# A 12-layer decoder kernel: statistics of the residual taken as it is written, and the loads of two stages awaited apart

## What was changed

A helper `measure` takes statistics of the tiles of `x_res` that have just been added to, into two tiles that last over all stages. The adding code of L0a, L0x, L1a, L1x, L1f, L2x, L3a and L3x calls it for the row before, ahead of the work on the next row, and once more at the end of the stage for the last tiles. The stage behind each (L0x, L0f, L1x, L1f, L2a, L2f, L3x, L3f) takes no statistics of its own, and ScalarE makes the factors of all 16 tiles at once. L1a, L2x and L3a still measure at their start. In the routed stages the gate is loaded first and awaited by itself before the logits; the other constants are awaited behind them. The load of the L1f weights goes from the normalisation of L1x to its row 1 in the queue of SyncE, with a wait ahead of the quantisation.

```diff
@@ -112,6 +112,8 @@
         self.ident = sb("ident", [P, P])
+        self.tile_stats, self.mean_var = sb("tile_stats", [P, NT, 6]), sb("mean_var", [P, NT, 2])
+        self.measured = False
         self.scattered = ctx.enter_context(nc.semaphore("rows_scattered"))
@@ -146,6 +148,21 @@
+def measure(c, vec, ch, ts):
+
+    for t in ts:
+        last = vec.bn_stats(c.tile_stats[:, t, :], c.x[:, t, :])
+    ch.link(last)
+    for t in ts:
+        last = vec.bn_aggr(c.mean_var[:, t, :], c.tile_stats[:, t, :])
+    ch.link(last)
+
+
+def take_measured(c):
+    measured, c.measured = c.measured, False
+    return measured
+
+
 def transpose_tokens(c, tag, src, dstT):
@@ -182,10 +199,11 @@
         sb = c.tiles(stack, tag)
-        stats = sb("stats", [P, NT, 6])
-        mv = sb("mv", [P, NT, 2])
+        measured = take_measured(c)
+        stats, mv = c.tile_stats, c.mean_var
         rstd = sb("rstd", [P, NT, 3])
         floor = sb("floor", [P, 1])
+        roots = 1 if measured else NBLK
         var_scale, var_floor = (1.0 + eps, eps * eps) if twice else (1.0, eps)
@@ -204,7 +222,7 @@
                 for n in range(NBLK + 1):
-                    if n < NBLK:
+                    if n < NBLK and not measured:
                         for t in range(4 * n, 4 * n + 4):
@@ -214,7 +232,7 @@
                         continue
-                    dve.wait_ge(sig("rstd"), n)
+                    dve.wait_ge(sig("rstd"), min(n, roots))
                     if dst is None and n >= 3:
@@ -245,8 +263,9 @@
                 def root(n):
-                    ts = slice(4 * n, 4 * n + 4)
-                    act.wait_ge(sig("mean_var"), n + 1)
+                    ts = slice(NT // roots * n, NT // roots * (n + 1))
+                    if not measured:
+                        act.wait_ge(sig("mean_var"), n + 1)
                     nc.scalar.activation(rstd[:, ts, 1], mv[:, ts, 1], ACT.Ln, bias=floor[:, 0:1], scale=var_scale).then_inc(sig("log_var"), 1)
@@ -255,21 +274,21 @@
                 act.wait_ge(sig("floor"), 1)
-                root(0)
-                root(1)
+                for n in range(min(2, roots)):
+                    root(n)
                 if dstT is None:
-                    for n in range(2, NBLK):
+                    for n in range(2, roots):
                         root(n)
                     for n in range(NBLK):
-                        if n + 2 < NBLK:
+                        if n + 2 < roots:
                             root(n + 2)
                     for n in range(NBLK):
-                        if also is None and 2 <= n + 1 < NBLK:
+                        if also is None and 2 <= n + 1 < roots:
                             root(n + 1)
...
@@ -331,7 +352,7 @@
         T_FIRST = KD * NBLK * (2 if context else 1)
-        pairs = [(gate[:], w[f"{tag}_gate"]), (iota[:], w["iota64"][:, 0:S]), (tri[:], w["tri_strict_ones"]),
+        pairs = [(iota[:], w["iota64"][:, 0:S]), (tri[:], w["tri_strict_ones"]),
                  (row_ids[:], w["row_ids"][:, 0:top, :]), (spare_ids[:], w["spare_ids"][:, 0:S])]
@@ -377,6 +398,7 @@
             def _(sp):
+                sp.dma_start(gate[:], w[f"{tag}_gate"]).then_inc(sig("gate_loaded"), 16)
                 for to, come_from in pairs:
@@ -489,7 +511,6 @@
-                pe.wait_ge(sig("loaded_sp"), 16 * len(pairs))
                 for n in range(NBLK + 1):
@@ -498,6 +519,8 @@
                             t_ring.fill(last)
+                    if n == 1:
+                        pe.wait_ge(sig("gate_loaded"), 16)
                     if n:
@@ -505,6 +528,7 @@
                 pe.wait_ge(sig("tri16"), 1)
+                pe.wait_ge(sig("loaded_sp"), 16 * len(pairs))
                 if shared:
...
@@ -716,18 +741,16 @@
                 for n in range(NBLK + 1):
-                    if n < NBLK:
-                        ts = range(4 * n, 4 * n + 4)
-                        for t in ts:
-                            last = v.bn_stats(stats[:, t, :], c.x[:, t, :])
-                        ch.link(last)
-                        for t in ts:
-                            last = v.bn_aggr(mv[:, t, :], stats[:, t, :])
-                        ch.link(last)
-                        v.tensor_scalar_add(rstd[:, 4 * n:4 * n + 4, 0], mv[:, 4 * n:4 * n + 4, 1], 1e-5).then_inc(sig("var_eps"), 1)
+                    if n < roots:
+                        if roots > 1:
+                            measure(c, v, ch, range(4 * n, 4 * n + 4))
+                        ts = slice(PER_ROOT * n, PER_ROOT * (n + 1))
+                        v.tensor_scalar_add(rstd[:, ts, 0], mv[:, ts, 1], 1e-5).then_inc(sig("var_eps"), 1)
+                    if 1 <= n <= roots:
+                        dve.wait_ge(sig("std"), n)
+                        ts = slice(PER_ROOT * (n - 1), PER_ROOT * n)
+                        ch.link(v.reciprocal(rstd[:, ts, 2], rstd[:, ts, 1]))
                     if n:
-                        dve.wait_ge(sig("std"), n)
-                        ch.link(v.reciprocal(rstd[:, 4 * n - 4:4 * n, 2], rstd[:, 4 * n - 4:4 * n, 1]))
                         for t in range(4 * n - 4, 4 * n):
@@ -1128,7 +1151,6 @@
             block_scale, block_inv = sb("block_scale", [P, 48]), sb("block_inv", [P, 48])
-            pairs += [(c.weights[:, i].rearrange("p (a b) -> p a b", b=w[f"L1f_{n}"].shape[2]), w[f"L1f_{n}"]) for i, n in enumerate(BY_BLOCKS)]
         if kind == "latent":
@@ -1191,6 +1213,10 @@
                         sp.dma_start(mask[r % 2][:], w["mask_pairs"][r]).then_inc(sig(f"mask{r % 2}"), 16)
+                    if c.weights is not None and r == 1:
+                        for i, n_ in enumerate(BY_BLOCKS):
+                            to = c.weights[:, i].rearrange("p (a b) -> p a b", b=w[f"L1f_{n_}"].shape[2])
+                            sp.dma_start(to, w[f"L1f_{n_}"]).then_inc(sig("next_weights"), 16)
                     if kind == "latent":
@@ -1526,6 +1552,9 @@
+                    if r:
+                        dve.wait_ge(sig("added"), r)
+                        measure(c, vec, ch, range(TB * (r - 1), TB * r))
                     xr = c.x[:, r * TB:(r + 1) * TB, :]
@@ -1537,8 +1566,6 @@
                         dve.wait_ge(sig("projected"), r + 1)
-                        if r:
-                            dve.wait_ge(sig("added"), r)
                         vec.tensor_tensor(y[:], proj, rowwise(bo), ALU.add).then_inc(sig("out_read"), 1)
@@ -1547,6 +1574,7 @@
                     wide = lambda t: t[:].unsqueeze(2).to_broadcast([P, 48, 32])
+                    dve.wait_ge(sig("next_weights"), 16 * len(BY_BLOCKS))
                     if k:
@@ -1608,6 +1636,9 @@
                 output(ROWS - 1)
+                dve.wait_ge(sig("added"), ROWS)
+                measure(c, vec, ch, range(NT - TB, NT))
+        c.measured = True
         sig.clear()
@@ -1713,6 +1744,9 @@
                         r, t = items[i]
+                        if i >= 2:
+                            dve.wait_ge(sig("added"), i - 1)
+                            measure(c, vec, ch, range(i - 2, i - 1))
                         bank = o_ring.take(dve)
...
@@ -1990,6 +2028,9 @@
                 def add(q):
+                    if q:
+                        dve.wait_ge(sig("y_added"), q)
+                        measure(c, vec, ch, range(2 * q - 2, 2 * q))
                     dve.wait_ge(sig("y"), q + 1)
...
@@ -2022,7 +2066,8 @@
         first, second = window[:, 0], window[:, 1]
-        stats, mv, rstd, floor = sb("stats", [P, NT, 6]), sb("mv", [P, NT, 2]), sb("rstd", [P, NT, 2]), sb("floor", [P, 1])
+        mv, rstd, floor = c.mean_var, sb("rstd", [P, NT, 2]), sb("floor", [P, 1])
+        roots = 1 if take_measured(c) else NBLK
         xn = [sb(f"xn{i}", [P, 4, D]) for i in range(2)]
@@ -2061,15 +2106,11 @@
                 for n in range(NBLK + 1):
-                    if n < NBLK:
-                        for t in range(4 * n, 4 * n + 4):
-                            last = vec.bn_stats(stats[:, t, :], c.x[:, t, :])
-                        ch.link(last)
-                        for t in range(4 * n, 4 * n + 4):
-                            last = vec.bn_aggr(mv[:, t, :], stats[:, t, :])
-                        last.then_inc(sig("mean_var"), 1)
+                    if n < NBLK and roots > 1:
+                        measure(c, vec, ch, range(4 * n, 4 * n + 4))
+                        vec.sem_inc(sig("mean_var"), 1)
                     if n:
-                        dve.wait_ge(sig("rstd"), n)
+                        dve.wait_ge(sig("rstd"), min(n, roots))
                         if n >= 3:
...
@@ -2323,7 +2368,7 @@
                     xr = c.x[:, r * TB:(r + 1) * TB, :]
-                    vec.tensor_tensor(xr, xr, res[:], ALU.add)
+                    vec.tensor_tensor(xr, xr, res[:], ALU.add).then_inc(sig("added"), 1)
...
@@ -2632,9 +2682,10 @@
                     def add(r):
-                        bank = d_ring.take(dve)
                         if r:
```

(32 more changed lines are left out.)

## The computation

```python
def _layernorm(x, axis=-1, eps=1e-05):
    m = jnp.mean(x, axis=axis, keepdims=True)
    v = jnp.var(x, axis=axis, keepdims=True)
    return (x - m) / jnp.sqrt(v + eps)
...
x = x + part(_layernorm(x), ...)     # twelve times, in sketch
```

## Where the time went without the edit

| | us |
|---|---|
| median of 3 runs | 3429.82 (3428.99 to 3434.86) |
| the profiled execution's own time | 3435.59 |
| its span | 3434.0 |
| PE busy | 2872.3 (84%) |
| VectorE (DVE) busy | 1905.0 (55%) |
| ScalarE (ACT) busy | 1691.4 (49%) |
| GpSimd (POOL) busy | 543.9 (16%) |

### Profiler output for the unedited kernel

One profiled execution on the slowest core, in us unless ns is written; L12 is line 12 of the kernel. 1 busy time (PEld: TensorE's weight loads), 2 busy tenths in 40 slices (PEclk: granted clock), 3 DMA queues, 4 the chain that ended last, 5 costly groups with the idle time before them and its releaser, 6 DMA issues. The chain is left out here.

```text
span 3434.0 us, 56018 instructions
## 1 busy us (share of the span) xinstructions
PE 2872.3 (84%) x19677; PEld 2103.5 (61%) x19677; DVE 1905.0 (55%) x4956; ACT 1691.4 (49%) x3782; POOL 543.9 (16%) x530
## 2 busy tenths in 40 slices
PE   6999999999978788578789875567998969996897
PEld 5777777777667567456556532455794545554685
DVE  6776777667557523677756647556013754334233
ACT  6676666666554222367667737333333335554221
POOL 2111011101123142100000000001110013333422
PEclk8999999999989799889999988767998989998898
DMA  3111111111100268400100000062993010001386
GB/s 129 47 38 37 38 47 38 38 38 38 38 24 2 87 212 299 140 1 2 43 17 11 2 1 0 1 106 99 337 341 121 1 54 26 26 26 62 132 284 206
DMA packets 143173, 273.48 MB, mean 80 GB/s; under 512 B 50576, under 2 KB 105104, under 8 KB 138032
## 3 DMA queue, kind: packets, MB, share of 16 engines
q1 hardware_dynamic: 126544, 237.60, 21.5%
q0 software_dynamic: 8688, 23.78, 1.9%
q10 hardware_dynamic: 7664, 8.51, 0.8%
HBM read 222.11 MB, written 47.74 MB: 79 GB/s over the span
## 5 line engine op out<-in xcount | busy, mean ns | idle before, releaser
L3019 ACT ACTIVATE L0a_ex<-bank,L0a_nb 128x128 f32<-128x128 f32 x512 | 145.2, 367 | 126.9 <-PE bank L2948 126.3
L1438 POOL TENSOR_TENSOR L3x_p<-L3x_p,L3x_rsum 128x512 f32<-128x512 f32 x128 | 130.6, 1040 | 415.4 <-DVE L3x_rsum L1509 415.4
L3285 DVE TENSOR_TENSOR L0a_ru<-bank,L0a_um 128x512 f32<-128x512 f32 x128 | 88.1, 688 | 179.0 <-PE bank L2940 164.6
L1491 DVE CUSTOM_DVE_ANT_0 L3x_s<-bank,L3x_bias 128x512 f32<-128x512 f32 x128 | 87.1, 681 | 177.4 <-PE bank L1263 177.4
L3276 DVE SCALAR_TENSOR_TENSOR L0a_xf<-L0a_xc,L0a_conv,L0a_xf 128x256 f32<-128x256 f32 x432 | 178.7, 481 | 9.2 <-ACT L0a_xf L3081 7.7
L3197 POOL TENSOR_TENSOR L0a_sum_sq<-L0a_sum_sq,L0a_sq 128x512 f32<-128x512 f32 x56 | 73.1, 1305 | 698.9 <-ACT L0a_sq L3116 698.9
L2862 PE MATMUL bank<-x_feat,L0a_wx 128*128 128x256 f32 x576 | 138.3, 392 | 4.1 <-ACT L0a_xc L3068 4.1
L2948 PE MATMUL bank<-L0a_ru,L0a_vm 128*128 128x512 f32 x256 | 137.8, 621 | 0.0
L2905 PE MATMUL bank<-x_feat,L0a_wz 128*128 128x256 f32 x512 | 118.4, 382 | 8.5 <-DVE L0a_yacc L3376 6.2
L1491 DVE CUSTOM_DVE_ANT_0 L1x_s<-bank,L1x_bias 128x256 f32<-128x256 f32 x256 | 94.3, 418 | 54.2 <-PE bank L1263 45.2
L2862 PEld LDWEIGHTS bank<-x_feat,L0a_wx 128*128 128x128 f32 x576 | 108.6, 195 | 25.3 <-issue 7.0
(11 more groups left out here) (707 smaller groups left out, 7438.6 us busy)
## 6 DMA issues: line engine op xcount, KB each, us to landing
L2f_wt<-in_L2f_w SPq DMA_DIRECT2D x23, 2180.0 KB, 10.4
L0f_wt<-in_L0f_w SPq DMA_DIRECT2D x39, 898.0 KB, 6.2
L3f_wt<-in_L3f_w SPq DMA_DIRECT2D x39, 768.0 KB, 5.2
L0a_wx<-in_L0a_wx SPq DMA_DIRECT2D x72, 256.0 KB, 3.1
L0a_wz<-in_L0a_wz SPq DMA_DIRECT2D x32, 512.0 KB, 4.2
L2a_band<-conv_taps SPq DMA_DIRECT2D x4, 2048.0 KB, 21.9
context_keys_values<-L2f_zeros ACTq DMA_DIRECT2D x32, 256.0 KB, 4.0
L0f_xs<-rows_by_expert SPq DMA_DIRECT2D x39, 128.5 KB, 3.5
```

The lines of the kernel that those rows point to most:

```text
L1438: nc.gpsimd.tensor_tensor(p_, p_, rsum[g // n % 2][:, g % n, :].to_broadcast([P, NK]), ALU.mult).then_inc(sig("divided"), 1)
L1491: ins = vec.tensor_tensor_reduce(out=s[:, at:at + nk], in0=bank[:, at:at + nk], in1=bias[r % 2][:, e, :], scale=-scale, scalar=3e38, op0=A ...
L3019: last = a(ex[g % 3][:, j, b * P:(b + 1) * P], bank[:, at:at + P], ACT.Exp, bias=nb[r % 2][:, b, h:h + 1])
L3285: rv.empty(vec.tensor_tensor(ru[g % 2][:], bank[:].rearrange("p (j t) -> p j t", j=2), um[:].unsqueeze(1).to_broadcast([P, 2, T]), ALU.mult))
```

## Measured

Change in run time: -0.23%.

The changed kernel takes 3424.85 us (median of 20 runs, 3415.3 to 3435.62), the kernel before 3431.26 us (20 runs, 3427.19 to 3438.51) beside it: a ratio of 0.9977, 95% interval 0.9969 to 0.9985, so about 8 us less by the ratio (the two medians lie 6.4 us apart). The profiled execution of the changed kernel has a span of 3423.5 us, 10.5 less than that of the kernel before; that one had come out 4.3 us above the median of its kernel, so the spans show the gain somewhat too large.

A forecast was written before the change was run, and what follows sets the result against it. TensorE was taken to wait at stage starts for normalised rows or loads and be mostly busy inside. 17 + 14 - 9 - 11 gave 11 us less: 3418 us, range 3403 to 3433.

The forecast's parts named there:

- the shorter starts: Stage starts without statistics: 17 us from five plain starts plus 14 us from L0f and L3f.
- the measurements: Added VectorE statistics: 9 us charged at eight stage ends and 11 us inside the stages.
- Plain starts, 3.4 us each: L1x, L1f, L2a, L2f, L3x: first transpose 1.6 us earlier, four TensorE-bound blocks without gaps; 3.4 us each, 17 us.
- L0x gains nothing: Start of L0x: no gain, since TensorE turns the context first.
- The loads of L0f and L3f, 14 us with the statistics: L0f and L3f starts: with only the gate awaited, normalisation sets the start, some 7.9 and 6.5 us earlier; 14 us.
- Stage ends, 1.1 us each: Eight stage ends: a last measurement of two tiles costs about 1.1 us each, 9 us against the gain.
- 11 us inside the stages: Inside stages, 1.1 us measurements seven more times each: most hides in VectorE's idle time, 11 us charged over all stages.
- The forecast way to the other side: All stages: most of the measurements' 60 us exposed ahead of TensorE's work; with 35 us exposed, 3443 us; slower 0.08.

## Afterwards

### Why the prediction was right, and which of its terms were not

The direction and the size were right: forecast were 11 us less, and about 8 came (ratio 0.9977, 0.9969 to 0.9985). But the sum came out closer than its terms, and that was luck: the shorter starts were worth some 38 us and not 31, the measurements cost 30 us and not 20, and the two errors offset each other.

**The main cause.** The change removes statistics and a wait for loads from the start of stages where nothing hides them, and it puts statistics into the stages and at their ends, where part of them is exposed. With all measurements left out (so that the output is wrong) and the starts as changed, the kernel took 0.9890 of the time before: the starts give 38 us. With them it took 0.9977: the measurements take 30 back. The net gain hangs on the loads, since with the statistics moved but all constants awaited first the kernel took 1.0023 (1.0010 to 1.0035), more than before.

**Plain starts, 3.4 us each: too small for most.** The forecast was that the first transpose comes 1.6 us earlier and that four blocks of 1.97 us each follow without gaps. The first half was right: in L1x the transpose comes 3.34 us after the start of the table load and came 4.92 after it. But the last of the four blocks now takes 1.09 us. The granted clock shows it, before and after, by stretches of L1x's start (columns: stretch, its length, busy us of PE, PEld, DVE, ACT and POOL with counts, granted clock, DMA share, GB/s):

```profile
1715.00:1719.00 4.00, 3.68 (x16) 3.28 (x16) 1.40 (x5) 2.11 (x5) 0.00 (x0) 0.50 0.23 97
```
```profile
1705.30:1709.00 3.70, 3.66 (x17) 3.41 (x18) 2.66 (x8) 1.79 (x3) 0.00 (x0) 0.50 0.40 136
1709.00:1712.00 3.00, 2.52 (x17) 2.04 (x16) 1.38 (x4) 2.42 (x5) 0.00 (x0) 0.86 0.00 0
```

Before, the blocks came with two pauses of 1 us for VectorE between them, and TensorE stayed at 0.50, the 1.2 GHz level, to the end. Without the pauses it worked through, and the clock rose within the four blocks, in L1x, L1f and L3x in every kernel with these starts. The last transposes of L1x ended 4.9 us sooner in the stage. The Trainium skill says in "TensorE: Matmul & The Clock Gate", section "What's actually happening", that the throttled state is the default and activity releases it. In these three stages the trace agrees, in L1x with 0.50 with pauses and 0.86 without.

In the routed stages, whose transposes alternate with narrow products of the gate, work without pauses was not enough. The first 12 us of L2f in the kernel before, in the changed one, and in one that differs from it only inside L3x, with the same columns:

```profile
2352.70:2364.70 12.00, 4.93 (x23) 4.56 (x23) 11.54 (x51) 4.27 (x9) 1.82 (x1) 0.50 0.73 274
```
```profile
2343.40:2355.40 12.00, 8.14 (x53) 7.78 (x54) 11.57 (x35) 4.96 (x8) 1.81 (x1) 0.64 0.75 276
```
```profile
2341.30:2353.30 12.00, 8.09 (x38) 7.72 (x39) 11.52 (x35) 3.95 (x7) 1.82 (x1) 0.50 0.74 276
```

TensorE was as busy in the last two, and the clock rose in one of them only. The logits of L2f reached VectorE 27.7 us into the stage before, 21.3 in the changed kernel, and 24.4 in three other kernels with the same start, where the clock stayed at 0.50. So 3.3 us of the gain come from the missing statistics, as forecast, and 3.1 from a clock that another kernel with the same code did not get; in L0f it never rose that early. What decides it isn't settled, and some 3 of the 38 us hang on it.

By the stage lengths with all measurements left out, L1x, L2f, L3x and L1f gained 5.8, 5.5, 4.9 and 4.2 us; in the kernels whose clock stayed low there, L2f took 276.3 to 282.9 us, against 279.9 before and 274.4 to 275.3 in the others. L2a was the exception. It gained 1.2 us: its first flip came 4.91 us into the stage and had come 5.00 into it. From the first subtraction to the first flip 3.02 us passed (2222.28 to 2225.30), and 1.50 before (2233.66 to 2235.16). In the changed kernel a GpSimd memset of the window starts 0.04 us ahead of these subtractions and takes 1.79 us; before, the subtractions came at the end of that memset.

**L0x gains nothing: wrong.** It was argued that TensorE turns the context first. It does, but L0x fell from 185.7 to 182.3 us, and took 185.8 in a kernel that puts its own statistics back. ScalarE copies the turned context, and before, between two copies, it made a factor that waited for VectorE's statistics (the first row; the second is the changed kernel):

```profile
974.86 0.30 ACT L250 ACTIVATE n0x_rstd<-n0x_mv,n0x_floor 128x4 f32<-128x4 f32 x1 [2.45 <-DVE n0x_mv L213]
```
```profile
977.92 4.36 ACT L288 ACTIVATE ctx_feat<-bank 128x512 f32<-128x512 f32 x8
```

After the change it makes all factors in one go, and the eight copies follow back to back. The transposes of x, which need the emptied banks, began 5.1 us into the stage (976.15 to 981.27) and no longer 7.8 (968.24 to 976.03).

**The loads of L0f and L3f, 14 us with the statistics: right.** The forecast was that TensorE starts 7.9 and 6.5 us earlier when it awaits the gate alone. The logits of L0f reached VectorE 24.6 us into the stage (1158.50 to 1183.11) where it had been 32.0 (1153.98 to 1186.01), 7.4 us sooner against 7.9 forecast; those of L3f came 6.1 sooner (30.7 and 24.6 us into it) against 6.5. The stages got 8.3 and 6.1 us shorter. The two parts of the change need each other here. With the loads awaited apart and all statistics left where they were, the two stages got 3.4 and 2.0 us shorter, as the second block of rows then waited for VectorE; with the statistics moved and all loads awaited first, 6.1 and 4.0 us of the gain were lost.

**Stage ends, 1.1 us each: right** where the last addition ends a stage (1.04 us at the end of L1a). The forecast named two statistics of 0.35 us and two aggregates of 0.1, which add up to 0.9; they took 0.75 and 0.25, with a short gap between them. Eight such ends make 9 us, an estimate, as the ends were not left out apart.

**11 us inside the stages: the mis-sized term.** Of the 30 us that the measurements cost, 9 are the ends by that estimate, so some 21 were paid inside. The forecast took VectorE's busy share for the measure of what stays hidden, and looked at L0x (64%) and L2x (53%), of which the first paid nothing. L2x paid 2.3 us at a granted clock of 0.84 (69.7 us, and 67.4 without measurements). At a clock of 0.80 to 0.81 it paid some 4 (68.1 in the kernel before; 72.0 to 72.4 in three kernels that measure there). Most of the bill came from other stages, 8.3 or 8.4 us each:

- L3a: VectorE fills the loop. Its pause in a row is 0.76 us and the measurement takes 1.05; with the measurement moved behind the attention heads of the next row it still cost most of what it had (the stage took 146.2 us against 148.5, and 140.2 without measurements). Behind TensorE's last product of the stage three measurements follow with VectorE alone, which works on for 11.1 us there and not 7.7.
- L3x: VectorE is busy for only 39%, but the measurement stood at the head of 3.1 us of its other work, with the next score behind. With the measurement moved four scores later it cost 3.5 us and not 8.4 in this stage. The kernel then took 0.9967 (0.9955 to 0.9980), which by itself isn't told apart from 0.9977.
- L0a: the waits of PE for one product of VectorE grew (total us, times, longest us; the kernel before, the changed one, and the one without measurements):

```profile
PE bank L2981 <- DVE L0a_yzT L3306: 4.6, 8, 1.1
```
```profile
PE bank L3035 <- DVE L0a_yzT L3360: 10.2, 13, 2.2
```
```profile
PE bank L3037 <- DVE L0a_yzT L3362: 4.2, 8, 1.1
```

TensorE is busy for 95% of this stage's body, yet this wait grew by 5.6 us, the same in every kernel that measures in L0a (10.2 or 10.3), while another, for the output's accumulator, fell from 6.2 to 3.0. At the end of the stage, where two measurements stand around the last addition, 2.0 us more are lost. That accounts for 4.4 of the 7.9 us by which L0a grew; where the rest goes isn't settled. L0a took 971.7 to 976.2 us in the four kernels that measure in it and 964.0 to 968.3 in the four that don't, so its cost is known to some 4 us only.

**The forecast way to the other side** was that 35 us of the measurements would be exposed inside the stages, beyond the ends. It was 21. With the statistics moved but all loads still awaited first, even this was enough to end above the time before (1.0023).

With no measurements in L0a, L3a and L3x, and the next stages taking their own, the kernel took 0.9951 (0.9933 to 0.9969). By the stage lengths these three pay 25 us, and the starts behind them, of L0x, L3x and L3f, are worth 3.1, 4.9 and 5.7 us, the last of them with its loads.

### What to carry to other kernels

Moving work off a stage's start was worth its length there, and more where the clock rose because TensorE no longer paused (4.9 us in L1x where 3.4 were forecast); in the routed stages the clock did not reliably follow. What it costs where it goes is not read from the busy share of the engine but from the longest stretch of its queue without a pause and from who waits behind it: a stage with VectorE 39% busy paid as much as one whose loop VectorE fills. A wait for loads and a wait for computed rows at the same spot hide each other, so take away both, or expect a fraction of either. And a stage length from one execution carries the luck of the clock: compare it over all kernels in which the stage's code is the same.

### What the runs showed of the hardware

A short VectorE instruction was held for the whole of a GpSimd memset. In the changed kernel the addition of eps to 16 variances starts 0.08 us behind GpSimd's clearing of `L2f_zeros` and ends with it:

```profile
2343.39 1.82 POOL L707 MEMSET L2f_zeros<- 128x2056 f32 x1 [119.35 <-POOLq L58]
2343.47 1.77 DVE L748 TENSOR_SCALAR L2f_rstd<-mean_var 128x16 f32<-128x16 f32 x1 [2.16 <-PEq L58]
```

In the kernel before, at the same place of L3f, statistics ran beside the same memset at their usual length (1.41 us for four), and the addition, of 4 variances, came later and took 0.17:

```profile
3159.29 1.81 POOL L682 MEMSET L3f_zeros<- 128x2056 f32 x1 [16.39 <-POOLq L58]
3159.33 1.41 DVE L722 BATCH_NORM_STATS2 L3f_stats<-x_res 128x6 f32<-128x256 f32 x4 [2.34 <-PEq L58]
...
3161.18 0.17 DVE L727 TENSOR_SCALAR L3f_rstd<-L3f_mv 128x4 f32<-128x4 f32 x1
```

The larger count doesn't explain it: the subtractions of whole 128x256 tiles took 0.41 us each (median) in that stage. Behind its table load ScalarE waited 0.6 us for this addition in each of L0f, L2f and L3f. The Trainium skill has this in "SBUF — State Buffer", section "Who interferes with whom": `tensor_scalar` can enter a mode that uses the pair of ports shared with GpSimd, and whichever engine issues first holds the pair for its whole instruction. The trace agrees, 1.77 us beside the memset against 0.17 without it. That this pair of ports is the reason was not tested apart.
